# A row-wise tower kernel: the second layernorm's output turned by a transposing DMA instead of TensorE, with parts of the step reordered

## The chip, the cores and the metric

One core of a Trainium2 chip runs the whole program. The metric is the device time in microseconds of that core, from start to end of one execution. Three executions of the kernel before give the median.

## The reference

The program builds an input from state-space parameters and then runs one block of a tower on 64 groups (`NT`) of 128 rows (`H`), each row 1024 long (`L`):

```python
h = _L0_tok_ref(L0_tok_log_dt, L0_tok_Lambda, x, 1024)
h = h + _L0_attn_ref(_layernorm(h, axis=-1))
h = h + _L0_ffn_ref(_layernorm(h, axis=-1), L0_ffn_W_org, L0_ffn_lora_down, L0_ffn_lora_up, L0_ffn_lora_keys, L0_ffn_Wq)
```

- `_L0_tok_ref` is a sum of 64 damped complex waves per row.
- `_L0_attn_ref` is an autocorrelation: `f = rfft(x)`, `corr = irfft(f * conj(f))`, the 6 largest values of `corr` and their delays, a softmax over these values, and the sum of the row shifted by each delay with these weights.
- `_L0_ffn_ref` is `base = x @ W_org.T` plus a mixture of 8 low-rank products (`lora_down` to 64 columns each, `lora_up` back to 1024), weighted by a softmax of scores. The scores come from the mean of x over the group's 128 rows, through `Wq` and `lora_keys`.

## The kernel before, in words

Three stages run one after the other: `tables` (small tables, scales of the weights), `generate` (the waves, written to `k_rows` in DRAM in 16 blocks, up to about 260 us) and `tower`, which this change touches. Here every engine has its own list of instructions, a function `step(r, u)`, which is called for the groups in turn; semaphores join the engines. One call works on several groups at once, told by an offset: `has(r, u, 2)` is work on group i + 2 when i = 2r + u is the step's own group. `upto(engine, name, r, u, off)` waits until the event `name` has happened for group i + off. Each engine, and the queue of DMAs that SyncE issues, works strictly in the order of its list.

What happens to one group, with the lines of the profile:

- Rows are loaded (`kt`, L750). ScalarE takes their sum and squares (L878, L880), GpSimd works out mean and variance (L812 to L821), ScalarE writes the normed row `xn` (L907).
- Fold: VectorE (L1040 to L1047) and GpSimd (L835 to L842) fold the row into `fo`. `fo` is split into a high and a low half in 16 bits, `fh` (L925, L1086), and a transposing DMA on SyncE turns it: `foT` (L778).
- TensorE's forward product gives `fe` (L1160, 24 matmuls of 256 columns). ScalarE squares it (L890), VectorE adds the parts to `pw` (L1025), it is split into `ph` (L900, L1037) and turned by a DMA: `pT` (L758). The inverse product (L1168, 12 matmuls) follows, placed behind `BACK_AT` chunks of the base product.
- VectorE makes the correlation from it (L1060, L1061), takes its three largest with their places (L1063 to L978, the lags), each counting twice for the mirrored delay, and the softmax weights `wfac` (L1092 to L1100).
- GpSimd adds each row's base to the lags (`idx`, L857) and gathers the shifted rows from `k_twice`, a doubled copy of the rows in DRAM (L767 writes it): three gathers (L862) into the buffers `gb`, then two mirrored gathers that add to `gb` in the DMA engine (L867). Each mirrored gather waits until its first one has landed.
- ScalarE starts the sum (L958), VectorE adds the three buffers (L1002 twice, L1006). The last of them makes `x2` and the event `x2_ready`. The next group's gathers wait for it, since they reuse `gb`, and `k_twice`'s next copy does as well.
- Second layernorm: statistics on VectorE (L985 to L992), two small GpSimd operations (L845, L847), ScalarE writes `x2n` (L947).
- Turning it: TensorE transposes `x2n` into PSUM (`tr`, L1174, 8 of them); ScalarE copies each chunk to 16 bits with the row sums `xsum` as its accumulator (L968, 8 times); VectorE subtracts for the low half (L1117, twice). That gives `xT`, high and low. VectorE multiplies the sums with `kq` (L1120) and reduces to the scores `sc` (L1124).
- Low-rank part: mean of the scores over the group (L1191), maximum (L1019), exponential (L894), `coef`; down product (L1136, 24 matmuls of 512 columns), scaled per expert on ScalarE (`hs`, L914), split into `hh` (L919, L1052), turned by a DMA: `hT` (L772). Base product (L1143, 48 matmuls) and `lora_up` (L1151, 24) add up in `acc`. VectorE adds it to `x2` (L1014), and SyncE stores (L753).

All 16-bit products take three passes (high x high, high x low, low x high).

The order in SyncE's list within a step is kt, out, pT, k_twice, hT, foT, kb. TensorE's order is forward, mean, down, two chunks of base, inverse, six chunks of base, the transposes, lora_up:

```python
down_product(x).then_inc(S["down_done"], 1)
base(x, range(0, BACK_AT))
backward().then_inc(S["i_done"], 1)
base(x, range(BACK_AT, IC)).then_inc(S["base_done"], 1)
transposes(tr_flat, x2n[:, :], 8).then_inc(S["t3_done"], 1)
```

Of the kernel before, what the change touches and what calls it, by code (L numbers as in the profile page):

```python
# [590 lines left out]
def tower(nc, v):  # L591
# [8 lines left out]
    with ExitStack() as ctx:  # L600
# [3 lines left out]
        def sem(name):  # L604
# [21 lines left out]
        x2n = sb("x2n", [P, L])  # L626
        xT = sb("xT", [P, 2, 2, IC, P], F16)
# [3 lines left out]
        mean_of = sb("mean_of", [P, P])  # L631
        xsum = sb("xsum", [P, IC])
# [7 lines left out]
        share = sb("share", [P, 1])  # L640
        per = sb("per", [P, 3])
# [13 lines left out]
        idx = sb("idx", [P, LAGS], U32)  # L655
        rowbase = sb("rowbase", [P, 1], U32)
# [74 lines left out]
        def _(sp):  # L731
# [3 lines left out]
            def step(r, u):  # L735
# [8 lines left out]
                p_need, h_need, fold_need = (number(r, 2, u + o + 1) for o in (2, 0, 3))  # L744
# [54 lines left out]
        def _(pool):  # L799
# [3 lines left out]
            G.memset(per[:, 0:1], -1.0 / L).then_inc(const_ready, 1)  # L803
            G.memset(per[:, 1:2], 1.0 / L).then_inc(const_ready, 1)
            G.memset(per[:, 2:3], LN_EPS).then_inc(const_ready, 1)
            G.iota(rowbase[:, :], [[0, 1]], base=0, channel_multiplier=ROW).then_inc(const_ready, 1)
            pool.wait_ge(const_ready, 6)

            def scale1(r, u, off):
                a = (u + off) % 2  # L810
                upto(pool, "row_sum", r, u, off)
                G.tensor_tensor(c1[:, a, 1:2], rows1[:, 0:1], per[:, 0:1], ALU.mult).then_inc(S["mean1"], 1)  # L812
                upto(pool, "row_squares", r, u, off)
                G.tensor_tensor(share[:, :], rows1[:, 1:2], per[:, 1:2], ALU.mult).then_inc(S["share1"], 1)
                upto(pool, "share1", r, u, off)
                G.tensor_tensor(c1[:, a, 0:1], share[:, :], per[:, 2:3], ALU.add).then_inc(S["stats1"], 1)
# [12 lines left out]
            def step(r, u):  # L829
                if at(r, u, FIRST):  # L830
                    scale1(r, u, 3)
                if has(r, u, 3):
# [15 lines left out]
                if has(r, u, 4):  # L848
                    scale1(r, u, 4)
                if has(r, u, 2):  # L850

                    if at(r, u, -2):
# [4 lines left out]
                    G.tensor_tensor(idx[:, :], lag[:, :], rowbase[:, :].broadcast_to([P, LAGS]), ALU.add)\  # L857
                        .then_inc(S["idx_ready"], 1)
                    upto(pool, "idx_ready", r, u, 2)
                    pool.sem_inc(may_gather, 1)  # L860
                    for s in range(GATHERS):
                        G.indirect_dma_start(gb[:, s], None, twice[u % 2],  # L862
                                             bass.IndirectOffsetOnAxis(ap=idx[:, s:s + 1], axis=0)).then_inc(gathered[s], 16)
                    for s in range(2):
# [3 lines left out]
                                             bass.IndirectOffsetOnAxis(ap=idx[:, 3 + s:4 + s], axis=0),  # L868
# [4 lines left out]
        def _(act):  # L873
            A = nc.scalar.activation
            def rows(r, u, off):
                a = (u + off) % 2
                dma_upto(act, k_loaded, r, u, off)
                A(swept[:, :], kt[:, a], ACT.Copy, accum_out=rows1[:, 0:1]).then_inc(S["row_sum"], 1)  # L878
                upto(act, "mean1", r, u, off)
                A(swept[:, :], kt[:, a], ACT.Square, bias=c1[:, a, 1:2], accum_out=rows1[:, 1:2])\  # L880
                    .then_inc(S["row_squares"], 1)
# [364 lines left out]
```

## Time and profile before

| | |
|---|---|
| median of 3 executions | 2282.54 us (2275.8 to 2284.3) |
| the profiled execution's own time | 2288.44 us |
| its span | 2286.6 us |
| TensorE matmuls busy | 1888.1 us, 83% |
| VectorE busy | 1542.7 us, 67% |
| ScalarE busy | 1133.6 us, 50% |
| GpSimd busy | 852.3 us, 37% |
| DMA packets of SyncE's queue, share of 16 engines | 46.8% |
| DMA packets of GpSimd's queue, share of 16 engines | 29.6% |
| granted TensorE clock, mean | 0.931 |

The profile is of one execution. The span is the time between the first and the last record, 1.8 us less than the execution's own time. Busy time counts an engine's instructions, not its waits. The chain that ended last gives 38% to TensorE, 21% to DMA transfers (pT 11%, the gathers 9%) and 11% to VectorE. The program is in its steady state from about 500 to 2190 us.

### The profile page before, as it was taken

Reading aid. Unit: us, or ns where it says so; the run is one execution under the profiler, and the core shown is the slowest. Engines: PE = TensorE matmul, PEld = TensorE weight load, DVE = VectorE, ACT = ScalarE, POOL = GpSimd, SP = SyncE. Lnnn points to the kernel's source line nnn. Section 1 sums busy time; section 2 is a strip of 40 time slices with the busy share of each in tenths; the row PEclk is TensorE's granted clock in tenths of the full one; section 3 lists DMA queues with packets and bytes.
Section 4 is the critical chain, followed back from the end, with each engine's and each line's share of the span. In section 5 each row is a group of like instructions: output and inputs, shape, how many; then the busy total and the mean of one; then the engine's idle time right before and its main releaser. Section 6 shows DMA issues by size and latency. Waiting matters only on the chain.

```text
span 2286.6 us, 32704 instructions
## 1 busy us (share of the span) xinstructions
PE 1888.1 (83%) x9620; PEld 1041.2 (46%) x9620; DVE 1542.7 (67%) x3264; ACT 1133.6 (50%) x3163; POOL 852.3 (37%) x1044
## 2 busy tenths in 40 slices
PE   0477427888888998899888999888898998889889
PEld 0355314444444444444444444444444444444444
DVE  8999555666666666667666666666666666666662
ACT  6799644444444444444444444444444444444432
POOL 3000044344444444444444444344434443444431
PEclk9988758999999999999999999999999999999999
DMA  5377777888878878778888787787887878877873
GB/s 206 104 226 222 225 211 200 207 206 194 205 212 212 205 209 212 198 206 208 208 213 220 202 213 215 207 197 190 213 214 206 211 213 206 208 193 208 209 181 84
DMA packets 388361, 461.94 MB, mean 202 GB/s; under 512 B 280560, under 2 KB 280944, under 8 KB 388208
## 3 DMA queue, kind: packets, MB, share of 16 engines
q1 hardware_dynamic: 342256, 293.86, 46.8%
q0 software_dynamic: 46080, 167.79, 29.6%
q8 instruction: 10, 0.16, 0.0%
q14 instruction: 15, 0.12, 0.0%
HBM read 260.25 MB, written 134.22 MB: 173 GB/s over the span
## 4 chain that ended last, share of the span: by engine, by line
PE 38%; DMA 21%; DVE 11%; DVEq 6%; issue 4%; POOL 3%; ACT 3%; POOLq 0%; SPq 0%; ACTq 0%
PE acc L1143 17%; DMA pT<-ph 11%; PE acc L1151 10%; DMA gb<-k_twice,idx 9%; PE fe L1160 5%; PE fe L1168 5%; DVE part_sum L1002 4%; DVEq L1042 2%; POOL gb L862 2%; ACT sq L890 2%; PE tr L1174 2%; DVE ph L1037 1%; DVEq L1003 1%; POOL idx L857 1%; DVEq L1055 1%
## 5 line engine op out<-in xcount | busy, mean ns | idle before, releaser
L1143 PE MATMUL acc<-w,xT 128*128 128x512 f16 x3072 | 725.4, 395 | 0.0
L1143 PEld LDWEIGHTS acc<-w,xT 128*128 128x128 f16 x3072 | 314.1, 102 | 384.3 <-issue 54.6
L867 POOL DMA_INDIRECT gb<-k_twice,idx x128 | 203.3, 1588 | 380.4 <-DMA gb<-k_twice,idx 365.9
L1151 PE MATMUL acc<-u,hT 128*128 128x512 f16 x1536 | 342.0, 379 | 0.0
L1136 PE MATMUL hps<-d,xT 128*128 128x512 f16 x1536 | 341.8, 379 | 0.0
L1168 PE MATMUL fe<-inv,pT 128*128 128x258 f16 x768 | 140.1, 354 | 217.9 <-DMA pT<-ph 217.9
L1117 DVE TENSOR_TENSOR xT<-tr,xT 128x512 f16<-128x512 f32 x128 | 88.5, 692 | 243.7 <-ACT xT L968 243.7
L890 ACT ACTIVATE sq<-fe 128x1024 f32<-128x1024 f32 x64 | 65.5, 1024 | 345.0 <-PE fe L1160 345.0
L862 POOL DMA_INDIRECT gb<-k_twice,idx x192 | 197.3, 1027 | 92.3 <-POOL idx L857 52.1
L1136 PEld LDWEIGHTS hps<-d,xT 128*128 128x128 f16 x1536 | 150.9, 101 | 166.3
L1151 PEld LDWEIGHTS acc<-u,hT 128*128 128x128 f16 x1536 | 150.3, 98 | 167.0
L1160 PE MATMUL fe<-fwd,foT 128*128 128x256 f16 x1536 | 184.7, 279 | 48.4 <-DMA foT<-fh 48.4
L1168 PEld LDWEIGHTS fe<-inv,pT 128*128 128x128 f16 x768 | 89.1, 121 | 273.0 <-issue 247.2
L1002 DVE SCALAR_TENSOR_TENSOR part_sum<-gb,wfac,part_sum 128x1024 f32<-128x1024 f32 x128 | 171.1, 1336 | 37.0 <-DMA gb<-k_twice,idx 36.9
L583 PE MATMUL ps_k<-wav,wp 128*128 128x256 f32 x512 | 136.6, 433 | 71.5 <-DVE wp L567 71.5
L1160 PEld LDWEIGHTS fe<-fwd,foT 128*128 128x128 f16 x1536 | 153.0, 100 | 83.5 <-issue 50.1
L845 POOL TENSOR_TENSOR n<-c,mhalf 128x1 f32<-128x1 f32 x64 | 36.3, 568 | 401.6 <-DVEq L992 401.6
L914 ACT ACTIVATE hs<-hps,coef 128x64 f32<-128x64 f32 x512 | 112.0, 330 | 134.1 <-PE hps L1136 89.8
L968 ACT ACTIVATE xT<-tr 128x128 f16<-128x128 f32 x512 | 133.2, 291 | 58.4 <-PE tr L1174 58.4
L1014 DVE SCALAR_TENSOR_TENSOR x<-acc,scale,x 128x1024 f32<-128x1024 f32 x64 | 82.1, 1283 | 114.3 <-PE acc L1151 114.3
L583 PEld LDWEIGHTS ps_k<-wav,wp 128*128 128x128 f32 x512 | 111.5, 221 | 96.3 <-ACT kst L523 40.8
L958 ACT ACTIVATE part_sum<-kb,wfac 128x1024 f32<-128x1024 f32 x64 | 79.4, 1241 | 139.4 <-issue 75.1
(191 smaller groups left out, 2821.5 us busy)
## 6 DMA issues: line engine op xcount, KB each, us to landing
k_twice<-kt SPq DMA_DIRECT2D x128, 512.0 KB, 3.9
k_rows<-kst SPq DMA_DIRECT2D x64, 512.0 KB, 6.4
kt<-k_rows SPq DMA_DIRECT2D x64, 512.0 KB, 8.4
kb<-k_rows SPq DMA_DIRECT2D x64, 512.0 KB, 6.5
out<-x SPq DMA_DIRECT2D x64, 512.0 KB, 6.3
gb<-k_twice,idx POOLq DMA_INDIRECT x320, 8.7
wa<-in_w_re SPq DMA_DIRECT2D x16, 256.0 KB, 2.8
wb<-in_w_im SPq DMA_DIRECT2D x16, 256.0 KB, 3.0
```

The source lines that it names most:

```text
L583: last = nc.tensor.matmul(ps[:, j, q * PART:(q + 1) * PART], wp[:, u, j, 2 * q:2 * q + 2].rearrange("p a c -> p (a c)"), wav[:, u, j], sta ...
L862: G.indirect_dma_start(gb[:, s], None, twice[u % 2], bass.IndirectOffsetOnAxis(ap=idx[:, s:s + 1], axis=0)).then_inc(gathered[s], 16)
L867: G.indirect_dma_start(gb[:, s], None, twice[u % 2], bass.IndirectOffsetOnAxis(ap=idx[:, 3 + s:4 + s], axis=0), compute_op=ALU.add).then_i ...
L890: A(sq[:, :, :], fe[:, :, :], ACT.Square, scale=1.0 / 32).then_inc(S["sq_done"], 1)
L914: last = A(hs[:, e * R:(e + 1) * R], hps[:, e * R:(e + 1) * R], ACT.Copy, scale=coef[:, e:e + 1])
L968: last = A(xT[:, t, 0, c], tr[:, b, (c % 4) * P:(c % 4 + 1) * P], ACT.Copy, accum_out=xsum[:, c:c + 1])
L1002: stt(part_sum[:, :], gb[:, s], wf[:, t, s:s + 1], part_sum[:, :], ALU.mult, ALU.add)
L1136: m = mm(hps[:, :], x[:, a, c], d16[:, b, c], start=first, stop=last)
L1143: m = mm(acc[:, o], x[:, a, c], w16[:, b, c, o * 512:(o + 1) * 512], start=c == 0 and (a, b) == (0, 0), stop=False, skip_group_check=True)
L1151: m = mm(acc[:, o], hT[:, a, c], u16[:, b, c, o * 512:(o + 1) * 512], start=False, stop=c == RC - 1 and a == 1, skip_group_check=True)
L1160: m = mm(fe[:, part // 2, (part % 2) * Q:(part % 2 + 1) * Q], foT[:, a, 2 * part + c], fwd[:, b, 2 * part + c], start=c == 0 and (a, b) == ...
L1168: m = mm(fe[:, part, 0:MS], pT[:, a, 2 * part + c], inv[:, b, 2 * part + c], start=c == 0 and (a, b) == (0, 0), stop=c == 1 and a == 1)
```

## The change

- **The second layernorm's row.** The 8 transposes, the 8 copies with accumulator and the 2 subtractions from PSUM are gone. Instead ScalarE copies `x2n` to 16 bits (`xh`, high), VectorE subtracts for the low half behind the lags, and SyncE issues a transposing DMA of both halves (512 KB), behind foT and ahead of kb.
- **Row sums.** One VectorE reduction over `xT` (128 partitions, 16 chunks of 128, both halves) writes `halves`; an addition gives `xsum`; then come the same two instructions as before. They stand in the step that uses them, ahead of the gather sum, and maximum and coef behind the fold.
- **TensorE's order.** down ahead of the mean, `BACK_AT` 4 instead of 2, no transposes.
- **First layernorm.** Mean and variance are scaled by ScalarE instead of GpSimd, and this stands ahead of the copy of the inverse product.
- **Lags.** The row's base is added in the VectorE instructions that make the lags; the GpSimd addition `idx` is gone.
- **The low half of `fh`** is made ahead of the correlation instead of behind it, and `ph`'s low half ahead of the gather sum.

```diff
                 if has(r, u, 1):
+                    sp.wait_ge(S["x_lo"], x_need)
+                    sp.sem_inc(source_ready, 1)
+                    sp.dma_start(xT[:, (u + 1) % 2].rearrange("p a c h -> p (a c) h"),
+                                 xh[:, :, :].rearrange("p a f -> p (a f)"), transpose=True).then_inc(S["x_turned"], 16)
...
-                G.tensor_tensor(c1[:, a, 1:2], rows1[:, 0:1], per[:, 0:1], ALU.mult).then_inc(S["mean1"], 1)
-                G.tensor_tensor(share[:, :], rows1[:, 1:2], per[:, 1:2], ALU.mult).then_inc(S["share1"], 1)
-                G.tensor_tensor(c1[:, a, 0:1], share[:, :], per[:, 2:3], ALU.add).then_inc(S["stats1"], 1)
...
-                    G.tensor_tensor(idx[:, :], lag[:, :], rowbase[:, :].broadcast_to([P, LAGS]), ALU.add)\
-                        .then_inc(S["idx_ready"], 1)
-                    upto(pool, "idx_ready", r, u, 2)
...
+                A(c1[:, a, 1:2], rows1[:, 0:1], ACT.Copy, scale=-1.0 / L).then_inc(S["mean1"], 1)
+                A(c1[:, a, 0:1], rows1[:, 1:2], ACT.Identity, scale=1.0 / L, bias=eps[:, :]).then_inc(S["stats1"], 1)
...
+                    A(xh[:, 0], x2n[:, :], ACT.Copy).then_inc(S["x_hi"], 1)
...
-                    for b in range(2):
-                        for c in range(4 * b, 4 * b + 4):
-                            last = A(xT[:, t, 0, c], tr[:, b, (c % 4) * P:(c % 4 + 1) * P], ACT.Copy,
-                                     accum_out=xsum[:, c:c + 1])
...
+                if has(r, u, 0):
+                    upto(dve, "x_turned", r, u, 0, 16)
+                    V.tensor_reduce(halves[:, :, :], xT[:, u], axis=AX, op=ALU.add)
+                    dve.drain()
+                    V.tensor_tensor(xsum[:, :], halves[:, 0], halves[:, 1], ALU.add)
...
-                    ts(lag[:, 0:3], pick[:, 0, 0:3], 1.0, None, ALU.add)
+                    ts(lag[:, 0:3], pick[:, 0, 0:3], rowbase[:, 0:1], None, ALU.add)
...
+                    V.tensor_tensor(xh[:, 1], x2n[:, :], xh[:, 0], ALU.subtract).then_inc(S["x_lo"], 1)
...
-                    transposes(tr_flat, x2n[:, :], 8).then_inc(S["t3_done"], 1)
...
-            BACK_AT = 2
+            BACK_AT = 4
```

TensorE, one whole step, before:

```order
L1160 MATMUL fe<-fwd,foT 128x256 x24
L1191 MATMUL mean<-sc,mean_of 128x8
L1136 MATMUL hps<-d,xT 128x512 x24
L1143 MATMUL acc<-w,xT 128x512 x12
L1168 MATMUL fe<-inv,pT 128x258 x12
L1143 MATMUL acc<-w,xT 128x512 x36
L1174 MATMUL tr<-ident,x2n 128x128 x8
L1151 MATMUL acc<-u,hT 128x512 x24
```

and now:

```order
L1158 MATMUL fe<-fwd,foT 128x256 x24
L1134 MATMUL hps<-d,xT 128x512 x24
L1191 MATMUL mean<-sc,mean_of 128x8
L1141 MATMUL acc<-w,xT 128x512 x24
L1166 MATMUL fe<-inv,pT 128x258 x12
L1141 MATMUL acc<-w,xT 128x512 x24
L1149 MATMUL acc<-u,hT 128x512 x24
```

The mean moved behind down, the inverse products from behind 12 base products to behind 24, and the transposes are gone.

VectorE, from the step's first instructions to the fold, before (`x` is the addition of `acc`, `soft` the maximum of the mean and its scaling, then the reciprocal, `part_sum` a gather sum):

```order
L1014 SCALAR_TENSOR_TENSOR x<-acc,scale,x 128x1024
L1019 TENSOR_REDUCE soft<-mean 128x1
L978 TENSOR_SCALAR soft<-soft 128x1
L1025 TENSOR_TENSOR pw<-sq 128x512
L1026 COPY nk<-n 128x2
L1002 SCALAR_TENSOR_TENSOR part_sum<-gb,wfac,part_sum 128x1024
L1032 RECIPROCAL soft<-soft 128x1
L978 TENSOR_SCALAR coef<-ex,soft 128x8
L1037 TENSOR_TENSOR ph<-pw,ph 128x512
L1040 TENSOR_TENSOR evn<-xn 128x511
```

and now, from ph's low half on:

```order
L1019 TENSOR_TENSOR ph<-pw,ph 128x512
L1022 TENSOR_REDUCE halves<-xT 128x16
L1024 TENSOR_TENSOR xsum<-halves 128x8
L1026 TENSOR_TENSOR xkq<-kq,xsum 128x64
L1030 TENSOR_REDUCE sc<-xkq 128x8
L998 SCALAR_TENSOR_TENSOR part_sum<-gb,wfac,part_sum 128x1024
L1036 TENSOR_TENSOR evn<-xn 128x511
L1037 COPY evn<-xn 128x2
L1042 TENSOR_TENSOR fo<-evn 128x256
L1043 TENSOR_TENSOR fo<-evn 128x256
L1047 TENSOR_REDUCE soft<-mean 128x1
L974 TENSOR_SCALAR soft<-soft 128x1
```

The maximum of the mean moved from second place to behind the fold, and the four instructions of the row sums and scores stand ahead of the gather sum.

SyncE's DMAs in a step of the loop, now:

```order
L758 DMA_TRANSPOSE pT<-ph 128x8x128
L767 DMA k_twice<-kt 128x1024 x2
L772 DMA_TRANSPOSE hT<-hh 128x8x128
L776 REGISTER_ALU
L778 DMA_TRANSPOSE foT<-fh 128x16x128
L784 DMA_TRANSPOSE xT<-xh 128x16x128
L790 DMA kb<-k_rows 128x1024
```

The transfer of xT is new between foT and kb; the others keep their order.

## Rows read from the trace of the kernel before

**Rows 1.** Busy time by engine in windows: us, busy (x instructions), granted clock, DMA share, GB/s.

```profile
1000.00:1500.00 500.00, 449.55 (x2355) 238.85 (x2354) 336.31 (x794) 233.63 (x659) 214.36 (x264) 0.95 0.81 210
```

**Rows 2.** Timeline, the inverse products of one step: start us, busy us [idle before <- what ended it].

```profile
1221.76 2.70 PE L1168 MATMUL fe<-inv,pT 128*128 128x258 f16 x12 [2.94 <-DMA pT<-ph]
```

**Rows 3.** Timeline of one step, the gather's ring: start us, busy us, engine, line, operation [idle].

```profile
1220.67 1.28 DVE L1006 SCALAR_TENSOR_TENSOR x<-gb,wfac,part_sum 128x1024 f32<-128x1024 f32 x1
...
1222.99 2.15 SPq L772 DMA_TRANSPOSE hT<-hh  x1
...
1224.01 0.56 POOL L845 TENSOR_TENSOR n<-c,mhalf 128x1 f32<-128x1 f32 x1 [5.85 <-DVEq L992]
...
1224.98 0.43 DVE L1060 TENSOR_TENSOR cb<-fe,osb 128x257 f32<-128x257 f32 x1 [1.07 <-ACT osb L929]
...
1228.95 1.23 DVE L1086 TENSOR_TENSOR fh<-fo,fh 128x1024 f16<-128x1024 f32 x1
...
1230.28 2.08 SPq L778 DMA_TRANSPOSE foT<-fh  x1
...
1231.07 1.08 POOL L862 DMA_INDIRECT gb<-k_twice,idx  x1 [0.83 <-POOL idx L857]
...
1239.65 1.57 POOL L867 DMA_INDIRECT gb<-k_twice,idx  x1 [5.00 <-DMA gb<-k_twice,idx]
...
1245.70 1.55 SPq L758 DMA_TRANSPOSE pT<-ph  x1
...
1251.07 1.28 DVE L1006 SCALAR_TENSOR_TENSOR x<-gb,wfac,part_sum 128x1024 f32<-128x1024 f32 x1
```

**Rows 4.** The DMA issues, 500 to 2000 us: count, median us from issue to landing.

```profile
foT<-fh SPq DMA_TRANSPOSE x50, 6.0
pT<-ph SPq DMA_TRANSPOSE x49, 5.9
hT<-hh SPq DMA_TRANSPOSE x49, 4.6
```

**Rows 5.** Timeline of the same step, the ring through hT and hh.

```profile
1233.39 5.34 PE L1151 MATMUL acc<-u,hT 128*128 128x512 f16 x24
...
1238.57 2.78 PE L1160 MATMUL fe<-fwd,foT 128*128 128x256 f16 x24
...
1241.52 0.17 DVE L1019 TENSOR_REDUCE soft<-mean 128x1 f32<-128x8 f32 x1 [1.46 <-PE mean L1191]
...
1242.37 0.26 ACT L894 ACTIVATE ex<-mean,soft 128x8 f32<-128x8 f32 x1
1242.51 0.69 DVE L1025 TENSOR_TENSOR pw<-sq 128x512 f32<-128x512 f32 x1 [0.59 <-ACT sq L890]
...
1244.54 0.16 DVE L1032 RECIPROCAL soft<-soft 128x1 f32<-128x1 f32 x1
...
1246.79 1.75 ACT L914 ACTIVATE hs<-hps,coef 128x64 f32<-128x64 f32 x8 [1.74 <-PE hps L1136]
...
1248.64 0.63 ACT L919 ACTIVATE hh<-hs 128x512 f16<-128x512 f32 x1
```

**Rows 6.** The chain that ended last, one piece: start us, us, what.

```profile
1224.46 8.22 PE acc L1143 x36
```

**Rows 7.** Busy time by engine in two windows of two us, clock and DMA share.

```profile
1222.00:1224.00 2.00, 2.00 (x11) 1.40 (x10) 1.71 (x5) 0.00 (x0) 0.00 (x0) 0.50 0.61 244
...
1232.00:1234.00 2.00, 2.00 (x15) 1.39 (x13) 0.00 (x0) 1.06 (x4) 1.39 (x3) 1.00 1.12 208
```

**Rows 8.** Timeline of GpSimd at the last gather, without a fold transfer beside it.

```profile
2231.13 1.03 POOL L862 DMA_INDIRECT gb<-k_twice,idx  x1 [0.81 <-POOL idx L857]
...
2236.48 1.57 POOL L867 DMA_INDIRECT gb<-k_twice,idx  x1 [1.79 <-DMA gb<-k_twice,idx]
```

**Rows 9.** One line's instructions: count, ns min/median/max, L857.

```profile
L857 POOL TENSOR_TENSOR idx<-lag,rowbase x64: 193/1197/1198, 321.5 to 2230.1; 128x5 uint32<-128x5 uint32 x64
```

**Rows 10.** The same for L1040.

```profile
L1040 DVE TENSOR_TENSOR evn<-xn x64: 678/1755/1781, 283.1 to 2186.5; 128x511 f32<-128x511 f32 x64
```

More of the change, by code:

```diff
@@ L639, in tower @@
         rows1 = sb("rows1", [P, 2])
-        share = sb("share", [P, 1])
-        per = sb("per", [P, 3])
+        eps = sb("eps", [P, 1])
         st2 = sb("st2", [P, 12])
@@ L654, in tower @@
         pick = sb("pick", [P, 2, 4])
-        idx = sb("idx", [P, LAGS], U32)
-        rowbase = sb("rowbase", [P, 1], U32)
+        rowbase = sb("rowbase", [P, 2])
         nv0 = sb("nv0", [P, 1])
@@ L842, in step @@
                     G.tensor_tensor(fo[:, 3], lo, hi, ALU.add).then_inc(S["fold_odd"], 1)
+                if has(r, u, 4):
+                    scale1(r, u, 4)
                 if has(r, u, 1):
@@ L925, in step @@
                     A(fh[:, 0], fo[:, :, :].rearrange("p a b -> p (a b)"), ACT.Copy).then_inc(S["fold_hi"], 1)
+                if has(r, u, 4):
+                    rows(r, u, 4)
                 if has(r, u, 2):
@@ L1047, in step @@
                     V.tensor_tensor(fo[:, 1], lo, hi, ALU.subtract).then_inc(S["even_folded"], 1)
+                if has(r, u, 0):
+                    upto(dve, "mean_done", r, u, 0)
+                    V.tensor_reduce(soft[:, 0:1], mean[:, :], axis=AX, op=ALU.max)
+                    dve.drain()
+                    ts(soft[:, 1:2], soft[:, 0:1], -SCORE).then_inc(S["smax_done"], 1)
+                if has(r, u, 0):
+                    upto(dve, "sexp_done", r, u, 0)
+                    V.reciprocal(soft[:, 3:4], soft[:, 2:3])
+                    dve.drain()
+                    ts(coef[:, :], ex8[:, :], soft[:, 3:4]).then_inc(S["coef_ready"], 1)
                 if has(r, u, 1):
@@ L1204, in step @@
                     base(x, range(BACK_AT, IC)).then_inc(S["base_done"], 1)
-                if has(r, u, 1):
-                    upto(pe, "xT_lo", r, u, 0, 2)
-                    upto(pe, "x2n_ready", r, u, 1)
-                    transposes(tr_flat, x2n[:, :], 8).then_inc(S["t3_done"], 1)
                 if has(r, u, 0):
+                    if at(r, u, 0):
+                        pe.wait_ge(up_lo, 1)
                     upto(pe, "h_turned", r, u, 0, 16)
-                    for c in range(RC):
-                        if at(r, u, 0):
-                            pe.wait_ge(up_lo, 1)
-                        m = lora_up([c])
-                    m.then_inc(S["acc_done"], 1)
-            BACK_AT = 2
+                    lora_up(range(0, 1))
+                if has(r, u, 0):
+                    lora_up(range(1, RC)).then_inc(S["acc_done"], 1)
+            BACK_AT = 4
             steps(pe, step)
```

106 lines of the change are left out of this document (44 added, 62 removed).

## The prediction

> **What bounds the kernel now.** I read the busy times by engine first. In the steady stretch TensorE is busy 90% of the time, VectorE 67%, and the DMA engines 81% [rows 1]. None is full, so the waits decide. One step (one group of 128 rows) takes 30.4 us: that is the distance between two starts of L1006, the instruction that finishes x2 [rows 3]. I set the zero of a step at its end, 1220.67 + 1.28 = 1221.95.
>
> TensorE's one wait per step is for pT: 2.94 us before the inverse products [rows 2]. After it the granted clock is 0.50, which is 1.2 instead of 2.4 GHz [rows 7]. The 12 inverse products then take 2.70 us. At the rate of lora_up (24 matmuls of 512 columns in 1238.57 - 1233.39 = 5.18 us [rows 5], 0.216 each) they would take 1.31. The 36 base products behind them take 8.22 instead of 7.78 [rows 6]. The low clock costs 1.8 us a step, the wait 2.9.
>
> The second ring runs through the gathers. From x2 to the first gather's issue: 1231.07 - 1221.95 = 9.1 us. From there to the next x2: 1252.35 - 1231.07 = 21.3 us. The sum is 30.4 too [rows 3]. A gather may not start before x2_ready, since it writes buffers that the sums read, and x2 may not be summed before the mirrored gathers land. So this ring is as tight as TensorE's, and removing TensorE's wait alone cannot shorten the step.
>
> **The change, part by part: TensorE.** It loses 8 transposes (about 0.9 us), and with BACK_AT = 4 twelve more base products stand ahead of the inverse products, and down_product too is ahead of the mean. The inverse products come 2.6 us later after forward than before, and ph is finished earlier, as its low half no longer stands behind a gather sum and coef. Both close the wait for pT. What TensorE has to do at full clock is 96 x 0.216 + 2.6 + 1.3 = 24.6 us. So TensorE alone would allow a step of 25 us. The question is what the other rings allow.
>
> **The gather's ring.** Up to the gather:
> - x2 to the end of the statistics: 1224.01 - 1221.95 = 2.1 us, unchanged.
> - The low half of fh now stands here: +1.2. Before, cb waited about 1 us for osb at this place [rows 3], so only 0.2 of it is new: cb starts at 3.25 instead of 3.03.
> - cb to the end of the top three: 1228.95 - 1224.98 = 4.0. The lags are ready at 7.2.
> - From there to the first gather: 2.1 us before (1228.95 to 1231.07). The idx addition is gone. It took 1.20 us against 0.19 alone [rows 9], because it ran beside a VectorE instruction with two SBUF inputs (the low half of fh), and 0.8 us passed behind it. Now the low half of xh, of the same size, starts at the same moment. Bounds: 0.2 us if the gather isn't held by it, 1.3 if it is. I take 1.0, nearer to rows 9, which show being held.
>
> The first gather is issued at 8.2, 0.9 us sooner.
>
> From the gather to the next x2 it was 21.3 us. At the last gather, with no fold transfer and no kt load beside it, the first mirrored gather is issued 2236.48 - 2231.13 = 5.35 us after the first gather [rows 8]; in steady state it is 1239.65 - 1231.07 = 8.6 [rows 3]. So what shares the DMA engines there costs 3.2 us. In the new order foT leaves this place (it is issued at 4.6 instead of 8.3), but xT, of the same size, comes into it: the low half of xh starts at 7.2, and an issue follows 1.33 us after such a start (1230.28 - 1228.95), at 8.5. Against the gather that is 1.1 us later than foT was. Then pT: it was issued at 1245.70, 23.75 after x2 and near the gathers' end. It will be issued about 6.2 us after forward's start, some 5 us sooner in the step, and so ahead of part of the second mirrored gather's data. pT has half of foT's bytes. The whole of rows 7's second window (2 us, full DMA engines, 208 GB/s, only the foT transfer issued before it) puts foT's 512 KB at 2.5 us, so pT at 1.3. Bounds for this part: 21.3 (xT only takes foT's place) and 21.3 + 1.1 + 1.3 = 23.7. I take 23.0. **Ring: 8.2 + 23.0 = 31.2 us**; with the lower bounds 7.4 + 21.3 = 28.7, with the upper 8.5 + 23.7 = 32.2.
>
> Here a rule can be weighed. The row shows a transposing transfer at 208 GB/s with the DMA engines full. The Trainium skill (Advanced Engine Details and Errata, X-Bar Transpose) says such transfers run as fast as regular ones, at 350 to 400 GB/s. By it xT would occupy the engines for 1.4 us instead of 2.5, and the ring would be 30.1 us, no slower than now.
>
> **The ring through hT and hh.** hT is issued behind k_twice, which waits for x2_ready: 1222.99 - 1221.95 = 1.0 us, and it lands 4.6 later [rows 4]. Before, this was hidden: base products ran until 1232.7. Now:
> - x2 to hT landed: 5.6.
> - lora_up 5.2, and 1.8 more if TensorE has been idle and its clock is low. xT is issued at 8.5, lands 6.0 later [rows 4] at 14.5; forward ends at about 15.3; down, mean, base, inverse, base end at about 33.6, which is 2.2 in the next step of 31.4. TensorE then waits 3.4 us for hT, more than the 2.94 after which the clock is low now. So F, forward's start, is at 12.6.
> - F to pw 1242.51 - 1238.57 = 3.9 [rows 5]; pw, the high half and the hand-overs 1.5; the low half of ph 0.6. At F + 6.1 the new reduction starts. It reads 2048 elements. From pw (0.69 for 512) and fh (1.23 for 1024) an element costs 1.05 ns, so 2.3 us. With the three small instructions behind it (0.16 to 0.25 each, as around coef) sc is ready at F + 9.1.
> - gather sum 1.45 to F + 10.55, the fold of evn 1.9 (0.68, the minimum, for its first [rows 10], since GpSimd's half should be over by then; 1.1 more if it isn't), to F + 12.45.
> - Only now the maximum of the mean, which before ran ahead of all this. Maximum to exponential 1242.37 - 1241.52 = 0.85, exponential with its sum 0.5, reciprocal and coef 0.5: F + 14.3.
> - hs 1248.64 - 1246.79 = 1.85, hh 0.73, its low half 0.65, the last gather sum 1.28: x2 at F + 18.8.
>
> Before, F to x2 was 1252.35 - 1238.57 = 13.8: hs waited for down (1.74 idle in its row), not for coef. **Ring: 12.6 + 18.8 = 31.4 us**; without the low clock 29.6, with a contended fold 32.5.
>
> ScalarE loses 16 copies from PSUM and gains the high half of xh and two small ones; its moved rows fill the idle time that it has before osb. GpSimd's arithmetic gets shorter. Both are hidden behind the two rings; if not, x_lo would be late and xT with it, at first within TensorE's slack.
>
> **The sum.** The longer ring is 31.4 us against 30.4. About 61 of the 64 steps run so: 61 x 1.0 = +61 us on the profiled execution's 2288.4, giving 2349. That execution lies 5.9 above the median of 2282.5, so the forecast for the median is 2343 us. Its own range, from 30.8 to 32.2 a step, is 2307 to 2392.
>
> **Rivals.**
> 1. Faster: TensorE stays awake. If its waits split into short ones (for sc, for hT), the clock doesn't fall, the hh ring is 29.6 us, and if the gather isn't held by x_lo and pT finds a gap, the gather's ring is 28.7 to 29.6. For it: 2.94 + 1.8 us are really removed [rows 2, 7]. It decides at whether the wait for hT is one long one, behind which the clock is low. Step 29.6: -0.8 x 61 = -49, 2234 us; at the bounds' best -1.7 x 61 = 2179.
> 2. No change: xT just takes foT's place, and pT or the held gather costs what the idx addition gives back: 7.4 + 23.0 = 30.4 us, while the clock loss of the hh ring stays under 0.8 us. 2271 to 2294 us. The Trainium skill's rate for transposes, above, would end here as well.
> 3. The DMA engines become the bound. They are busy 0.81 x 30.4 = 24.6 us a step, xT makes 27.1. Should they keep 19% idle, the step is 33.5 us: +3.1 x 61, 2470 us. Against it: that idle time comes from the rings' waits, not from the engines.
> 4. The change doesn't do what it says: the transposes and the PSUM copies are gone from the instruction order, so I give it nothing.
>
> **Chances.** Forecast 0.52, rival 1 0.27, rival 2 0.13, rival 3 0.08. Under 0.5% (11 us) a measurement can't tell a difference. Faster 0.27, same 0.13, slower 0.60. The range reaches down to 2235, which leaves out rival 1's better half, and up to 2400, which leaves out rival 3.
>
> **What would show it.** Right: no wait for pT any more; TensorE waits about 3.4 us for hT ahead of lora_up, with the clock at 0.50 behind it; the reduction takes 2.3 us; first gather 0.9 us sooner after x2, but x2 23 us after it; hs waits for coef, not for down. Wrong: PE's share rises over 0.90, hh's low half stands well before the mirrored gathers' landing, or the step is under 30 us.

## The result, and the profile after

The changed kernel takes **2522.76 us** (median of 4 runs, 2519.95 to 2524.62) against 2279.94 us for the kernel before (4 runs): ratio 1.1064, 95% interval 1.1037 to 1.109. It is 243 us slower. A step (one group of 128 rows) takes 34.1 us in the steady stretch, where it took 30.4 [rows 3]. The forecast was 2343 us. The sign was right, the size was not: the result lies outside the range (2235 to 2400). Of the four executions each of e1, e2 and e8 below, one came out over 1.5% above the fastest; the ratios leave it out, the medians hold it.

Busy time by engine, the page of the changed kernel (its profiled execution took 2524.62 us), and then its windows in steady state (us, PE, PEld, DVE, ACT, POOL busy, granted clock, DMA share, GB/s), to be set beside [rows 1]:

```profile
PE 1884.7 (75%) x9108; PEld 977.3 (39%) x9108; DVE 1717.7 (68%) x3328; ACT 1095.2 (43%) x2331; POOL 804.2 (32%) x787
```

```profile
1000.00:1500.00 500.00, 398.30 (x1962) 197.16 (x1961) 335.51 (x707) 195.85 (x396) 178.63 (x174) 0.90 0.87 200
```

TensorE's busy time in this stretch fell from 450 to 398 us. The DMA engines' busy share (the time that their packets took) rose from 0.81 to 0.87, yet they moved fewer bytes a second, 200 GB/s instead of 210. Nothing is full, so again the waits decide. The waits, 500 to 2000 us (us in total, times, longest), in 44 steps of 34.1 us:

```profile
POOL gb L865 <- DMA gb<-k_twice,lag: 339.9, 84, 7.2
...
PE hps L1134 <- DMA xT<-xh: 236.9, 44, 5.9
...
DVE halves L1022 <- DMA xT<-xh: 92.4, 44, 2.7
...
PE acc L1149 <- DMA hT<-hh: 61.2, 44, 2.2
...
DVE part_sum L998 <- DMA gb<-k_twice,lag: 33.0, 27, 1.8
...
PE fe L1166 <- DMA pT<-ph: 5.0, 5, 1.3
```

The wait for pT is gone (153 us in the same stretch before). In its place TensorE waits 5.4 us a step for xT, the new transfer, at the start of the down product. VectorE's reduction waits for it too, 2.1 us a step. One step in the timeline:

```profile
1225.30 1.28 DVE L1002 SCALAR_TENSOR_TENSOR x<-gb,wfac,part_sum 128x1024 f32<-128x1024 f32 x1
...
1232.37 5.36 PE L1149 MATMUL acc<-u,hT 128*128 128x512 f16 x24 [1.23 <-DMA hT<-hh]
...
1233.99 1.23 DVE L1097 TENSOR_TENSOR xh<-x2n,xh 128x1024 f16<-128x1024 f32 x1
...
1234.81 1.33 POOL L860 DMA_INDIRECT gb<-k_twice,lag  x1 [4.11 <-DVEq L1094]
...
1235.31 2.15 SPq L784 DMA_TRANSPOSE xT<-xh  x1
...
1237.56 2.78 PE L1158 MATMUL fe<-fwd,foT 128*128 128x256 f16 x24
...
1243.67 4.91 SPq L758 DMA_TRANSPOSE pT<-ph  x1
1245.78 1.57 POOL L865 DMA_INDIRECT gb<-k_twice,lag  x1 [7.12 <-DMA gb<-k_twice,lag]
1246.22 2.29 DVE L1022 TENSOR_REDUCE halves<-xT 128x16 f32<-128x2048 f16 x1 [2.64 <-DMA xT<-xh]
1246.24 7.27 PE L1134 MATMUL hps<-d,xT 128*128 128x512 f16 x24 [5.89 <-DMA xT<-xh]
...
1248.98 2.56 DVE L1026 TENSOR_TENSOR xkq<-kq,xsum 128x64 f32<-128x64 f32 x1 [0.19 <-issue]
...
1255.42 0.16 DVE L1047 TENSOR_REDUCE soft<-mean 128x1 f32<-128x8 f32 x1
...
1256.79 1.75 ACT L918 ACTIVATE hs<-hps,coef 128x64 f32<-128x64 f32 x8 [0.59 <-issue]
...
1259.89 1.28 DVE L1002 SCALAR_TENSOR_TENSOR x<-gb,wfac,part_sum 128x1024 f32<-128x1024 f32 x1
```

x2 is done at 1226.58. The first gather is issued at 1234.81, 8.2 us later, and the transfer of xT 0.5 us **behind** it. xT lands at about 1246.2, 10.9 us after its issue. Then come the down product, in good part at low clock (7.27 us; 5.34 at the full clock), and beside it the reduction; then mean, the fold, the maximum, coef, hs, hh and the last sum. The gathers are slower too: the first mirrored one waits 7.12 us for its first gather to land, where it waited 5.00 [rows 3]. From issue to landing, 500 to 2000 us (count, median us):

```profile
hT<-hh SPq DMA_TRANSPOSE x44, 4.7
foT<-fh SPq DMA_TRANSPOSE x44, 4.7
xT<-xh SPq DMA_TRANSPOSE x44, 10.4
pT<-ph SPq DMA_TRANSPOSE x44, 13.9
```

foT, which has xT's size and is now issued well ahead of the gathers, takes 4.7 us instead of 6.0 [rows 4]; pT, half as large, takes 13.9 instead of 5.9. The last group has no gather behind it. In the chain of waits its xT (start us, us) lands in

```profile
2491.53 4.29 DMA xT<-xh
```

So the same transfer in the same kernel takes 4.3 us alone and 10.4 beside the gathers. What the DMA engines do meanwhile is shown by windows of 2 us of the changed kernel, while xT is on its way and after it has landed:

```profile
1237.00:1239.00 2.00, 2.00 (x18) 1.49 (x17) 1.24 (x1) 0.66 (x1) 1.35 (x2) 1.00 1.33 167
1239.00:1241.00 2.00, 1.35 (x13) 0.96 (x10) 0.05 (x1) 0.62 (x1) 0.00 (x0) 1.00 1.03 151
1241.00:1243.00 2.00, 0.00 (x0) 0.00 (x0) 0.89 (x3) 1.18 (x3) 0.00 (x0) 1.00 1.14 100
1243.00:1245.00 2.00, 0.00 (x0) 0.00 (x0) 0.58 (x1) 0.99 (x1) 0.00 (x0) 0.58 1.23 98
1245.00:1247.00 2.00, 0.76 (x2) 0.28 (x3) 0.78 (x1) 0.00 (x0) 1.22 (x1) 0.50 1.05 395
1247.00:1249.00 2.00, 2.00 (x6) 0.76 (x5) 1.73 (x3) 0.00 (x0) 0.76 (x2) 0.50 0.99 393
```

The engines count as full in all six windows. While packets of xT and of the gathers are in flight together they move 167 GB/s and then less, down to 98, a quarter of the 393 to 395 of the gathers and plain transfers once xT has landed. The packets by queue (packets, MB, share of 16 engines) show which of the two gets slower. First SyncE's queue from 1231 to 1234 us, with the end of hT and foT on their way and no gather, then both queues from 1241 to 1245 us:

```profile
q1 hardware_dynamic: 2436, 0.61, 111.1%
```

```profile
q1 hardware_dynamic: 743, 0.19, 103.5%
q0 software_dynamic: 58, 0.20, 15.2%
```

Without gathers, a packet of a transposing transfer (some 250 bytes) takes 1.111 x 16 x 3.0 / 2436 = 0.022 us; beside the gathers it takes 1.035 x 16 x 4.0 / 743 = 0.089 us, four times as long. So a few bytes of xT hold the engines.

pT is issued by then too, but behind kb, kt and out in SyncE's list. In this step `out` is issued at 1239.74 and lands 13.3 us later, at 1253.0; pT lands 14.3 us after its issue, at 1258.0. So 9.4 of its 14.3 us pass before the transfer ahead of it has landed, and 4.9 after that.

The Trainium skill (DMA: Bandwidth & Descriptors, Rules for kernel authors) says: "A transpose next to ordinary DMAs needs nothing". Its row warns of two transposes that corrupt each other; for the time, these rows show that gathers as a neighbour cost a transpose 6 us.

### The profile page after: what moved, and what is told of

Read it like the earlier page. It is cut to its first block and busy times, and to the rows that moved or that the text cites. A ratio compares the mean times of both kernels' runs of the same rounds, so it can differ in the third digit from the quotient of the medians.

```text
span 2521.5 us, 30675 instructions
## 1 busy us (share of the span) xinstructions
PE 1884.7 (75%) x9108; PEld 977.3 (39%) x9108; DVE 1717.7 (68%) x3328; ACT 1095.2 (43%) x2331; POOL 804.2 (32%) x787
## 5 line engine op out<-in xcount | busy, mean ns | idle before, releaser
L1134 PE MATMUL hps<-d,xT 128*128 128x512 f16 x1536 | 469.6, 479 | 347.0 <-DMA xT<-xh 347.0
L1141 PE MATMUL acc<-w,xT 128*128 128x512 f16 x3072 | 683.4, 379 | 0.0
L1134 PEld LDWEIGHTS hps<-d,xT 128*128 128x128 f16 x1536 | 176.3, 118 | 627.0 <-DMA xT<-xh 328.7
L865 POOL DMA_INDIRECT gb<-k_twice,lag x128 | 206.2, 1611 | 508.6 <-DMA gb<-k_twice,lag 493.1
L910 ACT ACTIVATE ex<-mean,soft 128x8 f32<-128x8 f32 x64 | 17.1, 267 | 729.0 <-DVE soft L974 729.0
L860 POOL DMA_INDIRECT gb<-k_twice,lag x192 | 207.1, 1079 | 300.5 <-DVEq L1094 252.7
L1022 DVE TENSOR_REDUCE halves<-xT 128x16 f32<-128x2048 f16 x64 | 146.3, 2286 | 140.1 <-DMA xT<-xh 140.1
L998 DVE SCALAR_TENSOR_TENSOR part_sum<-gb,wfac,part_sum 128x1024 f32<-128x1024 f32 x128 | 203.9, 1593 | 52.4 <-DMA gb<-k_twice,lag 52.4
L1015 DVE TENSOR_TENSOR pw<-sq 128x512 f32<-128x512 f32 x64 | 44.3, 692 | 151.8 <-ACT sq L894 151.8
L951 ACT ACTIVATE x2n<-x,n 128x1024 f32<-128x1024 f32 x64 | 79.4, 1240 | 133.2 <-POOL n L850 133.2
L532 ACT ACTIVATE pr<-wb,s2b 128x64 f32<-128x64 f32 x512 | 123.8, 336 | 14.6 <-DVE s2b L549 14.6
```

Of the source, the lines that this page charges most:

```text
L532: last = nc.scalar.activation(pr[:, u, j, k], wb[:, u, j], ACT.Copy, scale=s2b[:, u, j, k:k + 1])
L860: G.indirect_dma_start(gb[:, s], None, twice[u % 2], bass.IndirectOffsetOnAxis(ap=lag[:, s:s + 1], axis=0)).then_inc(gathered[s], 16)
L865: G.indirect_dma_start(gb[:, s], None, twice[u % 2], bass.IndirectOffsetOnAxis(ap=lag[:, 3 + s:4 + s], axis=0), compute_op=ALU.add).then_i ...
L951: A(x2n[:, :], x2[:, t], ACT.Identity, scale=n2[:, 0:1], bias=n2[:, 1:2]).then_inc(S["x2n_ready"], 1)
L998: stt(part_sum[:, :], gb[:, s], wf[:, t, s:s + 1], part_sum[:, :], ALU.mult, ALU.add)
L1022: V.tensor_reduce(halves[:, :, :], xT[:, u], axis=AX, op=ALU.add)
```

## The experiments

Three theories stood against each other. **A, collision**: a transposing transfer and a gather that are issued into each other slow each other down, and what waits for the transfer sets the step. **B, order**: VectorE's new order (the maximum behind reduction and fold) sets it. **C, load**: xT's bytes are one transfer too many for the DMA engines. The kernel before was timed beside each group: 2276.88 us for the first four kernels, 2279.68 for the next four, 2279.53 for the last.

### e3_lags_only: one part of the change alone

The kernel before, with only the row's base moved into the lags:

```diff
-                    G.tensor_tensor(idx[:, :], lag[:, :], rowbase[:, :].broadcast_to([P, LAGS]), ALU.add)
...
-                    ts(lag[:, 0:3], pick[:, 0, 0:3], 1.0, None, ALU.add)
+                    ts(lag[:, 0:3], pick[:, 0, 0:3], rowbase[:, 0:1], None, ALU.add)
```

> The kernel before, with one part of the change: the row's base is added in VectorE's lags, GpSimd's addition is gone. No more bytes, no other order. Now the first gather is issued about 0.5 us ahead of foT instead of 0.8 us behind it. Theory A: foT takes 9 to 11 us instead of 6.0, forward waits for it, and the kernel gets slower by 1 to 6% though an instruction is gone: 2300 to 2420 us. Theories B and C: nothing of theirs is here; the gather's ring is 1.2 us shorter, TensorE's is not, so 2240 to 2280 us, faster or the same.

Measured: **2501.21 us**, ratio 1.0977 (1.0945 to 1.1009). There is no xT transfer here, no reduction and no new order. An edit that deletes an instruction of 1.2 us ahead of the gather costs 224 us, nearly as much as the whole change. Its timeline, waits and DMA issues:

```profile
1232.49 1.35 POOL L861 DMA_INDIRECT gb<-k_twice,lag  x1 [1.20 <-DVEq L1082]
1232.99 1.32 SPq L777 DMA_TRANSPOSE foT<-fh  x1
```

```profile
PE fe L1159 <- DMA foT<-fh: 248.4, 45, 6.5
```

```profile
foT<-fh SPq DMA_TRANSPOSE x44, 10.2
```

Before, foT was issued 0.8 us ahead of the first gather [rows 3] and took 6.0 us [rows 4]. Now the gather is 0.5 us ahead, and foT takes 10.2: the distance and the time of xT in the changed kernel. C can't explain this, as not a byte was added. A had foT's time and the wait right, but the cost too small: 2501 lies well above its 2300 to 2420.

### e5_lags_fold_first: the same, the order of issues restored

```diff
+                    sp.sem_inc(fold_issued, 1)
...
+                            pool.wait_ge(fold_issued, r * 2 + (u + 4))
```

The first line stands in SyncE's list behind foT, the second in GpSimd's ahead of the first gather.

> The kernel of e3 (the kernel before with the lags fused, 10% slower, foT in transit for 10.2 us) with one wait more: GpSimd issues the first gather only after SyncE has issued foT. The gather goes out about 1 us later, behind foT as in the kernel before. Theory A (a transposing transfer into which a gather is issued takes 9 us or more): foT is back at 6 us and the kernel at 2240 to 2300 us, though a wait was added. Against it (something else in the fused lags costs the 10%, such as the gather's own port, or the wait for three events): 2500 us or more, since the gather is only later.

Measured: **2313.4 us**, ratio 1.0146 (1.0105 to 1.0188). The gather now waits for SyncE's issue, and of the 224 us 34 are left. One step:

```profile
1240.58 2.01 SPq L778 DMA_TRANSPOSE foT<-fh  x1
...
1243.58 1.08 POOL L868 DMA_INDIRECT gb<-k_twice,lag  x1 [4.39 <-SPq L780]
```

foT is not only first again but 3.0 us ahead, more than the 0.8 of the kernel before. This trace gives no landing of foT; TensorE's wait for it over the whole run is 46.0 us, as in the kernel before (48.4), where it was 385.6 in e3. So the order of the two issues, with the distance that comes with it, decides over 188 us. The result is just above the 2240 to 2300 us that A had expected.

### e1_xlo_first, e12_after_pT_behind, e7_x_first_pT_behind: the changed kernel's two collisions

e1: xh's low half is made ahead of the two lag instructions, so xT is issued ahead of the gather.

```diff
+                        V.tensor_tensor(xh[:, 1], x2n[:, :], xh[:, 0], ALU.subtract).then_inc(S["x_lo"], 1)
                     ts(lag[:, 3:5], pick[:, 0, 0:2], -1.0, rowbase[:, 1:2], ALU.mult, ALU.add)
...
```

> The changed kernel, with the low half of xh made ahead of the two instructions that write the lags instead of behind them. The same work; only xT is issued about 0.7 us ahead of the first gather instead of 0.5 us behind it, as foT was before the change, and the gather about 1.2 us later. Theory A (collision: xT and the first gather, issued together with the gather first, run interleaved, so that xT takes 10.9 us instead of foT's 6.0, and all else waits for xT): xT's transit falls to 6 to 7 us, the step from 34.1 to about 31.5, about 2360 us. Theory B (VectorE's order: reduction ahead, maximum of the mean behind the fold): nothing is gained, the gather is later, 2520 to 2580 us. Theory C (DMA load: 512 KB more fill the engines): the same bytes, 2520 to 2580 us.

Measured: **2730.55 us**, ratio 1.1957 (1.1847 to 1.2067). xT's transit fell to 4.3 us, as A said, but the time went 208 us the wrong way, where A had said 2360. The cause is in the wait for pT: 224 us in 34 steps. pT is now issued at the same moment as the mirrored gathers (1224.17 and 1224.30) and takes 16.4 us (median). A's mechanism holds, but there are two such places, and I had reckoned with one.

e12: the change as it is; SyncE holds pT until the first mirrored gather has landed. e7: both edits together.

```diff
+                    if has(r, u, 1):
+                        sp.wait_ge(mirrored[0], mir_need)
                     sp.wait_ge(S["p_lo"], p_need)
```

> The change as it is, with pT alone held until the first mirrored gather has landed. Theory A (the step is set by xT's collision with the gather; pT's own 13.9 us were hidden behind the ring): xT stays at 10 to 11 us, pT falls to 3 to 5, and the time stays near 2523: 2450 to 2530. If pT's transfer was what slowed the gathers and with them the step: under 2420.

Measured: **2516.38 us**, ratio 1.1033 (1.1007 to 1.1059). pT takes 3.7 us instead of 13.9, xT still 10.3. What pT lost was real but hidden behind xT.

> The kernel of e1 (xT issued ahead of the first gather, xT in transit for 4.3 us, but pT for 9 to 24; 20% slower) with the same wait for pT. Theory A: both transfers are then free of gathers, pT at 3 to 6 us, and the step is the ring forecast for the change without a collision, 31.4 to 32.5 us: 2340 to 2410 us. Theory C (load): 2600 us or more, since the bytes are the same. Theory B (VectorE's order) by itself: 2500 us.

Measured: **2368.86 us**, ratio 1.0385 (1.0346 to 1.0423). xT takes 4.3 us, pT 3.5, foT 4.7. Against e12 the one edit is xh's low half, and it gives 147 us. In the timeline and the windows of e7, the transfer now goes first, 1.3 us ahead, and none of the windows shown falls to 100 GB/s (from 1206 to 1209 us SyncE's queue alone has packets, 0.48 MB of xT; the gather's follow when xT is nearly done):

```profile
1205.53 1.92 SPq L787 DMA_TRANSPOSE xT<-xh  x1
1206.82 1.07 POOL L863 DMA_INDIRECT gb<-k_twice,lag  x1 [5.14 <-DVEq L1100]
```

```profile
1207.00:1209.00 2.00, 2.00 (x13) 1.02 (x11) 0.62 (x5) 1.24 (x1) 1.70 (x2) 1.00 1.12 212
1209.00:1211.00 2.00, 2.00 (x21) 1.80 (x19) 1.11 (x1) 0.00 (x0) 1.10 (x2) 1.00 0.87 221
1211.00:1213.00 2.00, 2.00 (x13) 1.02 (x12) 0.44 (x1) 1.02 (x1) 0.00 (x0) 1.00 0.93 297
1213.00:1215.00 2.00, 2.00 (x11) 0.93 (x10) 1.32 (x4) 1.65 (x2) 1.44 (x1) 1.00 1.01 391
```

### e4_max_early, e9_x_first_max_early, e10_half_sums: what the order and the reduction cost

e4 is the change with maximum and coef ahead of VectorE's fold; e9 is e7 with the same edit:

```diff
+                if has(r, u, 0):
+                    upto(dve, "mean_done", r, u, 0)
+                    V.tensor_reduce(soft[:, 0:1], mean[:, :], axis=AX, op=ALU.max)
...
                 if has(r, u, 3):
                     upto(dve, "xn_ready", r, u, 3)
```

> The changed kernel with maximum, exponential's wait and coef ahead of the fold instead of behind it. Theory A: xT still lands 10.9 us after its issue; from the mean (7.1 us after xT) to the maximum 2.1 us passed, of which about 1.5 can go, so the step is 32.6 to 33.2 us, 2430 to 2470 us. Theory B: most of the loss goes, 2280 to 2350 us. Theory C: no change, 2510 to 2530 us.

Measured: **2454.98 us**, ratio 1.0774 (1.0741 to 1.0807). The order is worth 68 us; xT keeps its 10.4 us. So B holds for a part, and not for the larger one.

> Both collisions removed as before (xh's low half ahead of the lags, pT issued behind the first mirrored gather), and maximum and coef ahead of VectorE's fold of the next row. Theory A (the time is set by the transposing transfers, the rest by the ring down/reduction - mean - maximum - exponential - coef - hs - hh - last sum): the 1.9 us of fold leave that ring, of which 0.7 to 1.4 us a step show, so 2369 falls to 2285 to 2325; xT stays at 4.3 us, pT at 3.5. Rival C (the DMA engines' load is the bound): nothing moves, 2360 to 2375.

Measured: **2284.73 us**, ratio 1.0029 (1.001 to 1.0048). 84 us less than e7, with the same transfers in every step. The DMA engines move 224 GB/s here in the steady stretch, where the changed kernel moved 200. This is what refutes C. With both collisions and the late maximum taken out, the change's own design is even with the kernel before, not faster. What stays is seen in its waits:

```profile
PE mean L1197 <- DVE sc L1033: 148.7, 50, 4.1
```

TensorE stands 3 us a step at the mean, since the scores come late. That is no longer xT's doing: in one step it is issued at 1198.16 and lands 4.3 us later, at 1202.5, and the reduction starts 4.9 us after that, without any wait for a DMA in 50 steps. It stands behind ph's low half in VectorE's list, and the small instructions behind it are slow:

```profile
1206.82 0.69 DVE L1022 TENSOR_TENSOR ph<-pw,ph 128x512 f16<-128x512 f32 x1 [0.68 <-ACT ph L902]
1207.43 2.28 DVE L1025 TENSOR_REDUCE halves<-xT 128x16 f32<-128x2048 f16 x1
...
1209.79 1.73 DVE L1027 TENSOR_TENSOR xsum<-halves 128x8 f32<-128x8 f32 x1
...
1211.70 0.74 DVE L1029 TENSOR_TENSOR xkq<-kq,xsum 128x64 f32<-128x64 f32 x1 [0.19 <-issue]
```

e10 takes half of the reduction away; it leaves out the low half of the row sums:

```diff
-                    V.tensor_reduce(halves[:, :, :], xT[:, u], axis=AX, op=ALU.add)
+                    V.tensor_reduce(halves[:, 0], xT[:, u, 0], axis=AX, op=ALU.add)
...
-                    V.tensor_tensor(xsum[:, :], halves[:, 0], halves[:, 1], ALU.add)
+                    V.tensor_tensor(xsum[:, :], halves[:, 0], halves[:, 0], ALU.add)
```

> The kernel e9_x_first_max_early with the row sums of the high half alone (it leaves out the low half of the row sums), so the reduction reads 1024 elements instead of 2048 and takes 1.15 instead of 2.3 us. If the reduction lies on the ring that bounds that kernel: 0.7 to 1.2 us a step off, 45 to 75 us. If the gather's ring bounds it: under 15 us.

Measured: **2261.63 us**, ratio 0.9918 (0.9893 to 0.9942). 23 us for 1.15 us a step that VectorE has less, so a third of it is on the path and neither expectation was met. The wait at the mean falls to 50 us in 51 steps, but one for pT appears in its place (113 us in 42). The next ring is close behind.

### e8_ph_early_back4, e2_pe_turn, e6_pT_behind, e11_back6: without the transfer of xT

e8 is the kernel before with ph's low half early and BACK_AT 4, two parts of the change that were to end the wait for pT.

> The kernel before with two parts of the change: ph's low half ahead of the gather sum, and BACK_AT 4. pT is issued 1.5 to 1.9 us sooner, within about a microsecond of the second mirrored gather. Theory A: pT's transit rises from 5.9 to 7 to 12 us in many steps, the kernel is 1 to 4% slower: 2300 to 2370 us. Against it: TensorE's wait for pT of 3.1 us and the low clock go, and the kernel is 1 to 2% faster, 2235 to 2260 us, or the same where the gather's ring holds it.

Measured: **2370.44 us**, ratio 1.0387 (1.0326 to 1.0448). pT is issued sooner, into the mirrored gathers, and takes 9.6 us (5.6 to 15.9) instead of 5.9. TensorE still waits for it, 143 us in 44 steps (153 in 49 before): issued sooner, it lands no sooner. How the 91 us divide between this and BACK_AT 4 was not tried.

e2 is the changed kernel with the row turned by TensorE as before, the maximum early, and the mean ahead of down. Its other parts stay (first layernorm on ScalarE, the lags, the low halves of fh and ph, BACK_AT 4). e6 is e2 with pT held as in e12, and e11 is e6 with `BACK_AT = 6`.

> The changed kernel with the second layernorm's row turned by TensorE and copied from PSUM as before, mean ahead of down, maximum and coef early; everything else of the change stays (BACK_AT 4, lags fused, ScalarE's scaling, both low halves moved up). Theories A and C: without xT nothing collides at the gather (foT is issued 3 us ahead of it) and the load is as before, so the step is 29 to 30 us, 2190 to 2260 us, faster than the kernel before. Theory B: the order that it names is undone as well, so it expects the same. If it is slower than before, the rest of the change costs something that no theory holds.

Measured: **2377.04 us**, ratio 1.0449 (1.0408 to 1.0489), and so a miss for A as I then had it. xT's transfer is gone, yet pT takes 9.2 us (6.8 to 18.9). Windows of a step of e2, one of its longest, in which pT (issued 1222.74, landed 17.6 us later) collides with the second mirrored gather (issued 1222.65):

```profile
1229.00:1231.00 2.00, 0.91 (x5) 0.20 (x2) 0.30 (x1) 1.61 (x2) 0.00 (x0) 1.00 0.98 48
1231.00:1233.00 2.00, 0.00 (x0) 0.00 (x0) 1.28 (x1) 1.93 (x5) 0.00 (x0) 1.00 1.24 59
1233.00:1235.00 2.00, 0.00 (x0) 0.00 (x0) 0.69 (x1) 0.29 (x1) 0.97 (x2) 1.00 1.33 61
```

> The kernel of e2 (the row turned by TensorE, the rest of the change kept; 4.5% slower than before, pT in transit for 6.8 to 18.9 us) with one wait more: SyncE issues pT only after the first mirrored gather has landed, so that no mirrored gather is issued into it. Theory A: pT's transit falls to 3 to 5 us, the step is 30.0 to 31.0 us, 2250 to 2300 us. Against it (the load or the order costs the 4.5%): pT is only later, 2400 us or more.

Measured: **2191.09 us**, ratio 0.9602 (0.9565 to 0.9638). A transfer that is *held back* makes the kernel 186 us faster, more than A had expected (2250 to 2300). Its waits and DMA issues:

```profile
PE fe L1167 <- DMA pT<-ph: 118.1, 52, 3.5
```

```profile
pT<-ph SPq DMA_TRANSPOSE x52, 3.5
```

> The kernel e6_pT_behind with BACK_AT 6 instead of 4: 12 more base products (2.6 us) stand ahead of the inverse products, where TensorE waited 118 us in 52 steps (2.3 us) for pT. If that wait is on the path: 1 to 2 us a step off, 2191 falls to 2080 to 2140. If the gather's ring bounds it, the wait only moves (to hT or foT): 2170 to 2200. If the inverse products then come too late for the correlation, slower, 2200 to 2240.

Measured: **2140.58 us**, ratio 0.9382 (0.9357 to 0.9406). This is the fastest version: 6.2% under the kernel before and 15% under the changed one. Twelve more base products stand in the 2.3 us in which TensorE waited for pT, and the granted clock in the steady stretch is 1.00:

```profile
1000.00:1500.00 500.00, 466.77 (x2515) 243.34 (x2513) 340.35 (x855) 259.63 (x738) 213.38 (x213) 1.00 0.84 224
```

Collected, the time of a transposing transfer by what is issued beside it:

| transfer | its place | us to landing |
|---|---|---|
| foT, 512 KB | clear of the gathers, landed before the first is issued (after, e2, e6, e7) | 4.6 to 4.7 |
| xT, 512 KB | 1.3 us ahead of the first gather (e1, e7, e9) | 4.3 |
| foT, 512 KB | 0.8 us ahead of it (before, e8) | 6.0 |
| xT, foT | 0.5 us behind it (after, e12, e4; e3) | 10.2 to 10.4 |
| pT, 256 KB | behind the first mirrored gather's landing (e3, e6, e7, e9 to e12) | 3.1 to 3.7 |
| pT, 256 KB | ahead of that landing, behind the second one's issue (before, e5) | 5.9, 4.7 |
| pT, 256 KB | within about 1 us of a mirrored gather's issue (e8, e2, e1) | 9.6, 9.2, 16.4 |
| pT, 256 KB | ahead of the mirrored gathers, behind the kb, kt and out that xT holds up (after) | 13.9 |

## Why the prediction was wrong

**The step that failed** is in the ring through hT and hh: "xT is issued at 8.5, lands 6.0 later [rows 4] at 14.5". The issue time was right within 0.3 us (8.7). The landing was at 19.6. I took foT's 6.0 us for a transfer of the same size, and noted myself that it would be issued 1.1 us later against the gather than foT was; I priced this in the gather's ring, as 1.1 us, and not in the transfer. e3 shows that this 1.1 to 1.3 us of shift, from just ahead of the gather to just behind it, adds 4 us to a 512 KB transfer in the kernel before too. The 6.0 itself already held some of it: clear of the gathers the same transfer takes 4.3 to 4.7. With xT issued ahead of the gather instead, and nothing else changed, 147 us of the changed kernel's time go (e12 to e7).

By steps:

- *No wait for pT*: right (5 us in 44 steps), though pT's transit grew from 5.9 to 13.9 us, hidden by the longer wait for xT. In e1, where xT no longer hid it, it set the time.
- *First gather at 8.2, 0.9 us sooner*: 8.2 was right; the step of rows 3 was a late one, and over the 50 steps of the stretch the kernel before issues it 8.6 us after x2 (median by the starts in the trace), so it came 0.4 sooner. I counted this as a gain. It put the gather ahead of xT, and e3 shows that the same edit alone costs 224 us in the kernel before.
- *From the gather to x2, 23.0 us, at most 23.7*: measured 26.4, but the gathers don't set it. The last mirrored gather is issued at 1248.59 and lands 8.6 us later, 22.4 after the first gather; x2 starts 2.7 us after that, behind hs and hh. By itself this ring would have allowed a step of 8.2 + 22.4 + 1.3 = 31.9 us, within its bounds (28.7 to 32.2).
- *TensorE waits 3.4 us for hT and is at low clock behind it*: wrong in size. hT landed 5.8 us after x2 (5.6 forecast), but TensorE came to it late, waited 1.4 us a step, and lora_up ran at the full clock, 5.36 us. Forward started at 11.0, not 12.6. The long wait with the low clock behind it stands at down, for xT: 5.89 us, then 7.27 us for 24 matmuls.
- *Reduction 2.3 us*: right (2.286). *The three small instructions behind it 0.6 us in all*: the product with kq has a mean of 1.25 us in the profile after (0.27 alone), 2.56 in the step shown.
- *hs waits for coef, the maximum behind the fold*: right; taking that order back gave 68 us (e4) and 84 us (e9).
- *The longer ring, 31.4 us*: the steps average 34.0 (the one shown 34.6, the one before it 33.7). In the one shown, forward starts 1.6 us sooner, the reduction then waits 2.6 for xT, and the small instruction takes 2.3 more: 31.4 - 1.6 + 2.6 + 2.3 = 34.7. In the 25 of 44 steps in which that instruction takes 0.27 us, the gather sum behind it mostly waits for its gather instead, 33.0 us in 27 times, and the step is hardly shorter (33.9 us on average, against 34.2).

Freed of xT's collision and of pT's, the change measures 2369 us (e7), 26 us from the forecast. Its path is the one that I had worked out, but the nearness of the number is partly luck. In its step from 1197.56 to 1228.32 us forward starts at 11.1 instead of 12.6, and from there x2 takes 19.7 instead of 18.8, mostly as the small instructions behind the reduction take 2.3 us and not 0.6: 31.4 - 1.5 + 0.9 = 30.8. Two errors of opposite sign nearly cancel.

**The rivals.** The one with the nearest time, the DMA engines as the bound (2470 us), had the wrong cause: e9 moves the same transfers a step at 224 GB/s, in steps of 30 us (50 in 1500 us). TensorE staying awake was wrong here, and also for the change without its collisions: e7 and e9 are granted 0.95 in the steady stretch. Only e11, which turns the row on TensorE and has BACK_AT 6, shows 1.00. The Trainium skill's rate for transposes (Advanced Engine Details and Errata, X-Bar Transpose) isn't borne out: the window in which e7's xT is under way shows 212 GB/s with full engines, not 350 to 400. It would have shortened only the gather's ring, not the one of 31.4 us that gave the forecast, so rival 2 doesn't follow from it.

**What stays open.** Why a transposing transfer's packets take four times as long beside the gathers isn't settled. That it depends on when the two are issued against each other is shown (e3 against e5, e12 against e7); whether the order or the distance counts is not, since each edit changed both. Nor was it tried whether ordinary loads do the same to a transposing transfer as the indirect gathers do. Where the 34 us between e5 and the kernel before come from is open as well.

## What to carry to other kernels

A transfer's time from a profile belongs to its neighbours in flight: before moving one by even a microsecond, find what it will be issued ahead of or behind, and what its time was where it stood alone. When a forecast comes close, compare its terms too, as their errors can cancel. Taking an instruction out ahead of one of two racing issues can turn their order; pin an order that matters with a semaphore. A transfer that has slack may gain by being held back until the other kind has landed, and the matmuls then fill the time.

## What the runs showed of the hardware

- A transposing transfer issued 0.5 us behind an indirect gather takes 10.2 to 10.4 us, 1.3 us ahead of it 4.3. In the windows above in which both kinds are under way, the DMA engines show a busy share of 0.98 to 1.33 and move 48 to 167 GB/s; gathers and plain transfers without it move 391 to 395, xT alone 212 (e7). So the busy share can't be read as bytes moved.
- Beside the gathers a packet of a transposing transfer takes 0.089 us on average, without them 0.022.
- A VectorE instruction of 64 elements in a row takes 0.27 us alone and up to 2.58 beside GpSimd's additions: in the step shown (1248.98 to 1251.54) 2.56, ending 0.1 us behind a GpSimd addition of 1.85 us (1249.60 to 1251.45). The Trainium skill (SBUF — State Buffer, Terms) tells of a port pair that the two share as an exclusive lock, where "the loser **fully blocks**"; the trace agrees in so far as the product ends only when the addition has ended, though by the records it had started 0.6 us ahead of it.
